# ScalarE's table loads written by hand, two reciprocals of a gate made one, and a Gelu moved back

## The chip, the cores and the metric

The kernel runs on the eight cores of one Trainium2 chip, two dies of four cores. Cores 0 to 3 compute the first batch element, cores 4 to 7 the second. No core sends anything to another: each computes the first layer of its batch element in full, then its own 256 of the 1024 rows of the second layer. The metric is the device time of the slowest core. Before the change three runs gave 319.59, 320.39 and 320.87 us, median 320.39.

## The reference

Two layers on x of shape (2, 1024, 128). Each adds to x an attention and a feed-forward network of the normalised x. The part that the change touches is the gating of the first layer's attention (one head of width 128), between the projections and the scores:

```python
xn = layernorm(x)                                  # twice: once outside, once inside
q, k = l2norm(xn @ Wq), l2norm(xn @ Wk)            # rows of length 1
clock = softplus(xn @ clock_W + clock_b)
q, k = rope(q), rope(k)
gj = -softplus(xn @ gate_W + gate_b)
gj_cumprod = exp(clip(cumsum(gj, axis=1), -60, 50))
q = q * gj_cumprod
k = k / (gj_cumprod + 1e-8)
p = xn @ p_W + p_b
p_exp = exp(p - max(p, axis=1)) * clock
p_cum = cumsum(p_exp, axis=1)
q = q / (p_cum + 1e-8)
k = k * p_exp
w = softmax(mask(q @ k.T / sqrt(128)))             # 1024 x 1024, causal
out = w @ v
```

Beside it the first layer's feed-forward network is a chain of four wide products of width 512: `silu(x W1) * (x W2)`, `gelu(. H1)`, `gelu(. H2)`, `. W3`. Then come a Gelu network behind the attention, and the second layer: attention with 16 heads of width 8 twice, and eight experts.

## The kernel before

The program is written engine by engine, each with its own list of instructions; semaphores (`S[...]`) are the only order between them. `link(...)` makes an engine wait for the instruction that it has just issued. The 1024 rows (columns, once transposed) of the first layer are worked in two blocks of 512 (`BLK`), called 0 and 1.

TensorE's work of the first layer is cut into units: `z` (first products of the feed-forward network, read by a Silu on ScalarE and a product on VectorE), `h1` and `h2` (hidden products, each of 8 recorded matmul pieces of 512 columns, L796, and read by a Gelu), `y`, `qk`, `gate`, `clock`, `p`, `v`, `turn` (transposes of q and k after the rope, copied by ScalarE). `EARLY` lists those ahead of the first scores, `BESIDE[qt]` those beside score row `qt` of the attention, and `unit_banks` gives each unit PSUM banks in turn; a unit waits until the last reader of its bank is done. All engines go through the same lists.

The gating of a block runs so. VectorE takes the absolute value of gate and clock (`tmp`, `tmp2`). ScalarE makes softplus of them with Exp and Ln (`gate_exps`, `gate_logs`, L1336 to L1345), and Exp of p less its maximum. VectorE then does `decay` (cumulative sum of the gate, clipped), ScalarE `decay_exp`, VectorE `weights` (p times clock, its cumulative sum, plus 1e-8, reciprocal, L493 to L498), `gate_queries` (L500 to L507) and `gate_keys` (reciprocal of the decay plus 1e-8, L511 to L514). Block 0 does it ahead of the first scores. Block 1 does it beside rows 0 to 2 of the attention: `rope` and `decay` beside row 0, `weights` and `gate_queries` beside row 1, `gate_keys` beside row 2, since row 4 is the first that needs block 1.

For score row `qt` TensorE makes the scores (L910), VectorE their maximum (`peak`, L541), ScalarE the Exp with its sum (`exps_0`, L1378), TensorE transposes the result (L922), ScalarE copies it (`probs_turned`, L1385), TensorE weighs the values (L932), VectorE keeps the quotient (L550). The scores of row `qt + 1` are written only when the Exp of row `qt` has read its own.

ScalarE's function tables are loaded automatically: the compiler puts a load ahead of each activation whose function is not in the loaded set. Exp and Ln come from two sets there. Four activations of one element (`warm`) make it load a set early. GpSimd makes the inverse norms of the q and k rows (L1552, L1553), and later masks and sums. SyncE issues the loads; it also writes the turned row maxima of the second layer's attention (`m_t`) into the query slots, each group with a semaphore of its own in `m_loaded`.

## Time and profile before

| | |
|---|---|
| runs | 319.59, 320.39, 320.87 us |
| profiled execution | 322.56 us, its slowest core's span 320.8 us |
| spans of cores 0 to 3 | 320.8, 320.4, 320.6, 320.7 us |
| spans of cores 4 to 7 | 317.6, 319.7, 317.8, 316.9 us |
| TensorE busy | 295.2 us (92%), weight loads 168.2 us |
| VectorE busy | 195.7 us (61%) |
| ScalarE busy | 202.6 us (63%) |
| GpSimd busy | 44.7 us (14%) |
| chain that ended last | TensorE 58%, VectorE 20%, ScalarE 13%, unexplained 4%, GpSimd 3% |

The profile is that of core 0, the slowest. "Busy" is the time in which an engine had an instruction in work. Matmul ends are modelled, so TensorE's busy time says that it had work, not that it ran at its peak. A row names engine, line, operation and the tensors; "idle before <- releaser" in brackets is how long the engine stood still ahead of it, and which instruction ended that. Most SBUF tensors of the gating (`zg`, `zp`, `zc`, `q_t`, `tmp` and so on) are parts of one tensor and appear as `big`; the hidden layers appear as `we`, the softmax rows and the normalised q and k as `qk`.

### The profile page before, as it was taken

Reading aid. Unit: us, or ns where it says so; the run is one execution under the profiler, and the core shown is the slowest. Engines: PE = TensorE matmul, PEld = TensorE weight load, DVE = VectorE, ACT = ScalarE, POOL = GpSimd, SP = SyncE. Lnnn points to the kernel's source line nnn. Section 1 sums busy time; section 2 is a strip of 40 time slices with the busy share of each in tenths; the row PEclk is TensorE's granted clock in tenths of the full one; section 3 lists DMA queues with packets and bytes.
Section 4 is the critical chain, followed back from the end, with each engine's and each line's share of the span. In section 5 each row is a group of like instructions: output and inputs, shape, how many; then the busy total and the mean of one; then the engine's idle time right before and its main releaser. Section 6 shows DMA issues by size and latency. Waiting matters only on the chain.

```text
span 320.8 us, 4778 instructions; the slowest of 8 cores (316.9 to 320.8 us)
## 1 busy us (share of the span) xinstructions
PE 295.2 (92%) x1754; PEld 168.2 (52%) x1768; DVE 195.7 (61%) x358; ACT 202.6 (63%) x374; POOL 44.7 (14%) x83
## 2 busy tenths in 40 slices
PE   7999989978999998998979899999999899989993
PEld 3455444526445565786634345443444444459993
DVE  4868694996806302343897485788888993514214
ACT  2568975894346438324477765667768799984433
POOL 0191030000003204201422610101100101000000
PEclk9998899999999999998899999999999999999889
DMA  6987403000000200044000081110100000000000
GB/s 140 337 240 17 113 0 98 0 2 0 0 0 6 94 0 1 2 137 127 0 0 0 1 258 41 20 13 2 22 4 2 2 1 3 0 2 1 2 0 16
DMA packets 11367, 13.67 MB, mean 43 GB/s; under 512 B 5192, under 2 KB 8272, under 8 KB 10960
## 3 DMA queue, kind: packets, MB, share of 16 engines
q1 hardware_dynamic: 11344, 13.37, 16.6%
q8 instruction: 14, 0.23, 0.3%
q14 instruction: 9, 0.07, 0.1%
HBM read 12.86 MB, written 0.46 MB: 42 GB/s over the span
## 4 chain that ended last, share of the span: by engine, by line
PE 58%; DVE 20%; ACT 13%; issue 4%; POOL 3%; DMA 1%; ACTq 0%; DVEq 0%; POOLq 0%
PE ps L796 9%; PE ps L1076 7%; PE ps L1098 6%; PE ps L1112 6%; ACT qk L1478 5%; PE ps L1181 5%; PE ps L1231 5%; PE ps L803 4%; DVE neg_m L628 3%; PE ps L1002 3%; PE ps L868 2%; PE ps L910 2%; DVE big L498 2%; DVE big L511 2%; PE ps L932 2%
## 5 line engine op out<-in xcount | busy, mean ns | idle before, releaser
L628 DVE TENSOR_REDUCE neg_m<-ps 128x1 f32<-128x1024 f32 x64 | 75.8, 1220 | 18.1 <-PE ps L1076 17.8
L1478 ACT ACTIVATE qk<-ps 128x512 f32<-128x512 f32 (+1 forms) x128 | 73.0, 600 | 17.6 <-PE ps L1098 17.0
L796 PE MATMUL ps<-we,wf 128*128 128x512 f32 x128 | 59.6, 612 | 1.2 <-ACT we L1280 1.2
L796 PEld LDWEIGHTS ps<-we,wf 128*128 128x128 f32 x128 | 24.0, 196 | 27.9 <-issue 27.0
L1098 PE MATMUL ps<-qslot,kslot 128*128 128x256 bf16 x128 | 24.4, 275 | 1.3 <-issue 1.3
L1098 PE MATMUL ps<-qk,kslot 128*128 128x256 bf16 x128 | 23.0, 275 | 0.4
L1513 ACT ACTIVATE qk<-ps,cols 128x256 f32<-128x256 f32 x32 | 12.9, 472 | 14.2 <-PE ps L1181 14.2
L1098 PEld LDWEIGHTS ps<-qslot,kslot 128*128 128x128 bf16 x128 | 10.2, 97 | 20.4 <-ACT qk L1478 8.4
L1112 PE MATMUL ps<-qk,wf 128*32 128x256 f32 x256 | 20.5, 391 | 0.0
L1076 PE MATMUL ps<-kslot,qk 128*128 128x512 bf16 x58 | 17.8, 380 | 1.7 <-DVE neg_m L628 1.1
L1076 PE MATMUL ps<-kslot,qslot 128*128 128x512 bf16 x57 | 17.4, 380 | 1.4 <-ACT kslot L1426 0.9
L1181 PE MATMUL ps<-stage_t,we 128*128 128x256 f32 x64 | 17.8, 415 | 0.0
L752 DVE SCALAR_TENSOR_TENSOR stage<-ps,gates,stage 128x128 f32<-128x128 f32 x14 | 4.3, 346 | 21.6 <-PE ps L1231 21.6
L789 PE MATMUL ps<-big,wf 128*128 128x512 f32 x32 | 15.3, 604 | 2.2 <-issue 1.9
L1231 PEld LDWEIGHTS ps<-we,qk 128*128 128x128 f32 x128 | 16.6, 205 | 0.4
L1231 PE MATMUL ps<-we,qk 128*128 128x128 f32 x128 | 16.7, 289 | 0.0
L541 DVE TENSOR_REDUCE nm<-ps 128x1 f32<-128x128 f32 (+7 forms) x8 | 6.1, 758 | 16.5 <-PE ps L912 16.5
L1098 PEld LDWEIGHTS ps<-qk,kslot 128*128 128x128 bf16 x128 | 9.7, 98 | 10.5 <-ACT qk L1478 5.1
L1002 PE MATMUL ps<-big,we 128*128 128x512 bf16 x47 | 12.8, 382 | 1.5 <-DVE big L583 1.0
L1181 PEld LDWEIGHTS ps<-stage_t,we 128*128 128x128 f32 x64 | 12.1, 205 | 2.4 <-issue 0.4
L1426 ACT ACTIVATE kslot<-ps,cst 128x512 bf16<-128x512 f32 x16 | 10.9, 686 | 3.8 <-PE ps L1002 3.7
L1592 POOL CAST m_split<-neg_m 128x8 bf16<-128x8 f32 x8 | 1.5, 190 | 83.5 <-DVE neg_m L628 83.5
(244 smaller groups left out, 482.0 us busy)
## 6 DMA issues: line engine op xcount, KB each, us to landing
we<-in_L_ffn_We SPq DMA_DIRECT2D x2, 1024.0 KB, 7.6
wf<-in_wf SPq DMA_DIRECT2D x1, 1280.0 KB, 17.0
rot<-in_rot SPq DMA_DIRECT2D x1, 1024.0 KB, 12.6
wf<-in_wf SPq DMA_DIRECT2D x1, 1024.0 KB, 15.3
w<-in_w SPq DMA_DIRECT2D x1, 960.0 KB, 10.1
we<-in_sel_k SPq DMA_DIRECT2D x1, 768.0 KB, 5.4
we<-in_sel_q SPq DMA_DIRECT2D x1, 768.0 KB, 5.4
w<-in_w SPq DMA_DIRECT2D x1, 580.0 KB, 19.2
```

Source lines behind the costliest of these rows:

```text
L628: v.tensor_reduce(neg_m[:, g % 2, at:at + 1], pair, AX.X, ALU.max, negate=True).then_inc(S["ring_free"], 1)
L789: ins = mm(ps[:, b, :], wf[:, WF[w] + fc * P:WF[w] + (fc + 1) * P], xn_t[:, blk(n)], start=True, stop=True)
L796: ins = mm(ps[:, bank, :], wf[:, at:at + P], src[:, blk(fc)], start=fc == 0, stop=fc == FC - 1)
L803: ins = mm(ps[:, bank, tile(j)], src[:, fc * BLK + j * P:fc * BLK + (j + 1) * P], weights[:, fc * D:(fc + 1) * D], start=fc == 0, stop=fc ...
L1002: ins = mm(ps[:, bank, :], sel_k[:, at:at + P], k_parts[:, part, blk(s)], start=part == 0, stop=part == PARTS - 1)
L1076: ins = mm(ps[:, bank + f, :], qslot[a][:, own_slot(h), tile(qt)], kslot[a][:, h // 2, blk(f)], start=True, stop=True)
L1098: ins = mm(ps[:, score_bank(n), pair * OWN:(pair + 1) * OWN], kslot[a][:, h // 2, tile(s)], qslot[a][:, own_slot(h), :], start=True, stop= ...
L1112: ins = mm(ps[VW * i:VW * (i + 1), 7, 0:OWN], va[a][:, s, GH * (g % GROUPS) + i, :], probs_of(a, step, (i % 2) * 2 * OWN + (i // 2) * OWN, ...
L1181: ins = mm(ps[:, 2 * (e % 2) + half, m * OWN:(m + 1) * OWN], we1[:, at:at + P], o1_t, start=True, stop=True)
L1231: ins = mm(ps[:, bank, tile(j)], qk[:, e % 2, fc * OWN + j * P:fc * OWN + (j + 1) * P], we2[:, at:at + D], start=fc == 0, stop=fc == FC - 1)
L1478: fn(probs_of(a, step, par * 2 * OWN, 2 * OWN), ps[:, score_bank(n), :], ACT.Exp, scale=HEAD_SCALE[a]).then_inc(S["probs_done"], 1)
L1513: fn(qk[:, e % 2, fc * OWN:(fc + 1) * OWN], ps[:, 2 * (e % 2) + fc // 2, (fc % 2) * OWN:(fc % 2 + 1) * OWN], ACT.Gelu, bias=col("be1", e * ...
```

## The change

- ScalarE loads its tables by hand (`table(name)`, which issues a load only if another set is loaded), and Exp and Ln come from one set. The four `warm` activations go. Each hand load stands where `table` is called, ahead of the waits that follow it.
- The Exps and Lns of the two blocks are ordered anew: block 0's Exps ahead of the copies that scale q and k, its Lns behind the copy of `p`; block 1's behind the Exps of p.
- The two reciprocals of a block become one: VectorE forms the sum of p_cum and 1e-8, and of the decay and 1e-8 (`offset`), multiplies them and takes one reciprocal (`inverses`). GpSimd meanwhile multiplies the decay by `offset`, and p_exp times clock by the sum (`products`). Queries are multiplied by the first product and the inverse, keys by the second and the inverse. GpSimd has `products(0)` ahead of the inverse norms of block 1.
- Beside row 1 of the attention, block 1's `gate_queries` is replaced by `inverses`; `gate_queries` and `gate_keys` both come beside row 2.
- On ScalarE, the Gelu of the last `h2` unit of block 0 moves behind the Exp of row 2 and the copy of row 1; the copies of block 1's q and k, which stood ahead of that Gelu, stay ahead of the Exp. In block 0 a third Gelu of `h1` now comes ahead of block 1's sums of squares.
- The eight semaphores `m_loaded` become two with larger counts.

The diff, cut to its core:

```diff
+TABLES = dict(exp=6, gelu=10, silu=18, sqrt=3)
...
+        offset = qk2[:, 1, 0:BLK], tmp[:, BLK:2 * BLK]
+        inverse = qk2[:, 1, BLK:2 * BLK], tmp2[:, BLK:2 * BLK]
...
-        m_loaded = [sem(f"m_loaded{g}") for g in range(ALL_G)]
+        m_loaded = [sem(f"m_loaded{g}") for g in range(2)]
...
                 link(v.tensor_tensor_scan(tmp2[:, at], ones, zp[:, at], before(tmp2, b), ALU.mult, ALU.add))
-                link(v.tensor_scalar(zc[:, at], tmp2[:, at], 1e-8, None, ALU.add))
-                link(v.reciprocal(zc[:, at], zc[:, at]))
+                v.tensor_scalar(zc[:, at], tmp2[:, at], 1e-8, None, ALU.add).then_inc(S["sums_ready"], 1)
+
+            def inverses(b):
+
+                dve.wait_ge(S["decay_exp"], b + 1)
+                v.tensor_scalar(offset[b], zg[:, blk(b)], 1e-8, None, ALU.add).then_inc(S["offsets_ready"], 1)
+                dve.wait_ge(S["sums_ready"], b + 1)
+                dve.wait_ge(S["offsets_ready"], b + 1)
+                link(v.tensor_tensor(inverse[b], zc[:, blk(b)], offset[b], ALU.mult))
+                link(v.reciprocal(inverse[b], inverse[b]))
 
             def gate_queries(b):
                 at = blk(b)
-                dve.wait_ge(S["decay_exp"], b + 1)
-                link(v.scalar_tensor_tensor(out=zc[:, at], in0=zg[:, at], scalar=1.0 / math.sqrt(D), in1=zc[:, at],
+                dve.wait_ge(S["products_ready"], 2 * b + 1)
+                link(v.scalar_tensor_tensor(out=zg[:, at], in0=zg[:, at], scalar=1.0 / math.sqrt(D), in1=inverse[b],
                                             op0=ALU.mult, op1=ALU.mult))
                 dve.wait_ge(S["q_kept"], b + 1)
-                v.tensor_tensor(q_t[:, at], q_t[:, at], zc[:, at], ALU.mult)
-                link(v.tensor_scalar(zg[:, at], zg[:, at], 1e-8, None, ALU.add))
+                v.tensor_tensor(q_t[:, at], q_t[:, at], zg[:, at], ALU.mult)
 
             def gate_keys(b):
                 at = blk(b)
-                link(v.reciprocal(zg[:, at], zg[:, at]))
-                link(v.tensor_tensor(zg[:, at], zp[:, at], zg[:, at], ALU.mult))
+                dve.wait_ge(S["products_ready"], 2 * b + 2)
+                link(v.tensor_tensor(zp[:, at], zp[:, at], inverse[b], ALU.mult))
                 dve.wait_ge(S["k_kept"], b + 1)
-                v.tensor_tensor(k_t[:, at], k_t[:, at], zg[:, at], ALU.mult).then_inc(S["qk_gated"], 1)
+                v.tensor_tensor(k_t[:, at], k_t[:, at], zp[:, at], ALU.mult).then_inc(S["qk_gated"], 1)
...
             weights(0)
+            inverses(0)
             gate_queries(0)
...
-            beside = {0: (rope, decay), 1: (weights, gate_queries), 2: (gate_keys,), 3: (lambda n: add_biases(0),),
+            beside = {0: (rope, decay), 1: (weights, inverses), 2: (gate_queries, gate_keys), 3: (lambda n: add_biases(0),),
...
+            def table(name):
+
+                if name != loaded[0]:
+                    nc.scalar.add_instruction(mybir.InstLoadActFuncSet(
+                        name=nc.get_next_instruction_name(), act_func_set_id=TABLES[name], ins=[], outs=[]))
+                    loaded[0] = name
...
             units(parts("z", 0, 2))
             square_sums(0)
             units([("p", 0, 0)])
+            gate_exps(0)
             unit_rows(0)
             units([("p", 1, 0)])
-            for s in range(2):
-                gate_exps(s)
+            gate_logs(0)
             act.wait_ge(S["pm_ready"], 1)
             for s in range(2):
                 fn(zp[:, blk(s)], zp[:, blk(s)], ACT.Exp, bias=pm[:, 2:3]).then_inc(S["p_exp"], 1)
-            link.wait()
-            for s in range(2):
-                gate_logs(s)
+            gate_exps(1)
+            gate_logs(1)
             units([("v", 0, 0), ("v", 1, 0), ("turn", 0, 0)])
             decay_exp(0)
-            units(parts("h1", 0, 0, 2))
+            units(parts("h1", 0, 0, 3))
             square_sums(1)
-            units(parts("h1", 0, 2))
+            units(parts("h1", 0, 3))
...
             for qt in range(KT - 2):
                 if qt == 1:
                     decay_exp(1)
-                    units(BESIDE[qt][0])
+                    units(BESIDE[qt][0][:1])
                 exps_0(qt + 1)
                 if qt != 1:
                     units(BESIDE[qt][0])
                 probs_turned(qt)
+                if qt == 1:
+                    units(BESIDE[qt][0][1:])
                 units(BESIDE[qt][1])
...
+            def products(b):
+
+                pool.wait_ge(S["offsets_ready"], b + 1)
+                g.tensor_tensor(zg[:, blk(b)], zg[:, blk(b)], offset[b], ALU.mult).then_inc(S["products_ready"], 1)
+                pool.wait_ge(S["sums_ready"], b + 1)
+                g.tensor_tensor(zp[:, blk(b)], zp[:, blk(b)], zc[:, blk(b)], ALU.mult).then_inc(S["products_ready"], 1)
+
+            row_sizes(0)
+            products(0)
+            row_sizes(1)
+            products(1)
```

## Rows read from the trace of the kernel before

**Rows 1.** Spans of the two dies, in us, and mean granted TensorE clock.

```profile
die 0 (median of its cores): 320.7 us, clock 0.971
die 1 (median of its cores): 317.7 us, clock 0.991
```

**Rows 2.** By stage, core 0: window, length, busy PE/PEld/DVE/ACT/POOL, clock, DMA, GB/s.

```profile
22.00:52.00 30.00, 28.82 (x85) 14.71 (x85) 25.29 (x32) 24.93 (x61) 6.11 (x5) 0.91 0.47 63
52.00:84.00 32.00, 27.74 (x109) 15.01 (x108) 25.23 (x36) 20.88 (x30) 0.00 (x0) 1.00 0.00 1
84.00:135.00 51.00, 49.08 (x197) 27.90 (x196) 14.83 (x43) 25.79 (x33) 9.60 (x9) 1.00 0.05 16
```

**Rows 3.** Chain that ended last, core 0: start us, us, what.

```profile
74.07 1.28 ACT L1275
...
78.26 3.36 DVE big L511
```

**Rows 4.** TensorE by time, core 0: start us, us, instruction, [idle before].

```profile
27.62 8.58 PE L796 MATMUL ps<-we,wf 128*128 128x512 f32 x16
...
47.10 3.67 PE L796 MATMUL ps<-we,wf 128*128 128x512 f32 x8 [0.87 <-ACT we L1280]
...
51.09 0.49 PE L910 MATMUL ps<-big 128*128 128x128 f32 x2 [0.31 <-DVE big L514]
...
68.28 0.71 PE L932 MATMUL ps<-big,rot 128*128 128x128 f32 x4 [1.74 <-ACT rot L1385]
...
79.79 1.96 PE L789 MATMUL ps<-big,wf 128*128 128x512 f32 x4 [0.82 <-issue]
...
81.58 0.83 PE L932 MATMUL ps<-big,rot 128*128 128x128 f32 x6
...
83.12 1.35 PE L910 MATMUL ps<-big 128*128 128x512 f32 x4 [0.71 <-DVE big L514]
...
84.53 7.10 PE L796 MATMUL ps<-we,wf 128*128 128x512 f32 x16
```

**Rows 5.** ScalarE by time, core 0.

```profile
25.59 2.17 ACT L1332 ACTIVATE qk<-ps,rn 128x128 f32<-128x128 f32 x8 [2.02 <-POOL rn L1553]
...
38.52 1.28 ACT L1349 ACT_TABLE_LOAD   x1
...
69.54 0.69 ACT L1275 ACTIVATE stage<-ps,cols 128x512 f32<-128x512 f32 x1
```

**Rows 6.** VectorE by time, core 0.

```profile
35.56 0.69 DVE L486 SCALAR_TENSOR_TENSOR big<-big 128x512 f32<-128x512 f32 x1 [2.42 <-ACT big L1345]
...
40.59 0.43 DVE L497 TENSOR_SCALAR big<-big 128x512 f32<-128x512 f32 x1
...
41.05 3.35 DVE L498 RECIPROCAL big<-big 128x512 f32<-128x512 f32 x1
...
45.16 0.69 DVE L506 TENSOR_TENSOR big<-big 128x512 f32<-128x512 f32 x1
```

**Rows 7.** GpSimd's instructions by form, core 0: busy us, mean ns.

```profile
L1581 POOL TENSOR_TENSOR big<-big 128x256 f32<-128x256 f32 x3 | 2.2, 723 | 0.3
L1593 POOL TENSOR_TENSOR m_rest<-neg_m,m_split 128x8 f32<-128x8 f32 x8 | 1.6, 202 | 0.8 <-POOL m_split L1592 0.2
```

**Rows 8.** Two GpSimd lines, core 0: ns min/median/max, first and last start.

```profile
L1558 POOL TENSOR_SCALAR rot<-w,cst x4: 603/706/1107, 102.9 to 105.2; 128x128 f32<-128x128 f32 x4
L1552 POOL TENSOR_SCALAR nrm<-ss x2: 242/650/1057, 23.2 to 45.2; 128x8 f32<-128x8 f32 x2
```

**Rows 9.** TensorE by time, core 4.

```profile
46.05 3.67 PE L796 MATMUL ps<-we,wf 128*128 128x512 f32 x8 [2.12 <-ACT we L1280]
50.75 0.49 PE L910 MATMUL ps<-big 128*128 128x128 f32 x2 [1.03 <-DVE big L514]
```

**Rows 10.** TensorE by stretch, core 0: window, length, busy, clock, DMA, GB/s.

```profile
26.00:32.00 6.00, 6.00 (x23) 0.81 0.81 17
155.00:160.00 5.00, 4.91 (x25) 0.82 0.00 0
```

More of the change, by code:

```diff
@@ L248, in build @@
         sm = sb("sm", [P, 4])
+        offset = qk2[:, 1, 0:BLK], tmp[:, BLK:2 * BLK]
+        inverse = qk2[:, 1, BLK:2 * BLK], tmp2[:, BLK:2 * BLK]
         one_col = sb("one_col", [P, 1])
         zeros = stage_t[:, 0, 0:BLK // 2].bitcast(BF16)
-        warm = sb("warm", [P, 1])[:, :]
         eps0 = sb("eps0", [P, 1])[:, :]
@@ L297, in build @@
             "p_psum clock_psum v_kept ss_ready rn_ready qk_scaled rope_ready rope_t_psum zg_kept zp_kept zc_kept q_kept k_kept "
-            "pm_ready logs_ready p_exp decay_ready decay_exp qk_gated "
+            "pm_ready logs_ready p_exp decay_ready decay_exp sums_ready offsets_ready products_ready qk_gated "
             "vw_psum vw_kept fold_psum fold_kept "
@@ L632, in keep_turned @@
                 if g >= 2:
-                    dve.wait_ge(m_loaded[g - 2], 32)
+                    dve.wait_ge(m_loaded[g % 2], 32 * (g // 2))
                 bank = ring_bank()
@@ L1090, in key_scores @@
                 if s == par == 0:
-                    pe.wait_ge(m_loaded[g], 32)
+                    pe.wait_ge(m_loaded[g % 2], 32 * (g // 2 + 1))
                 if n >= 2:
@@ L1251, in _ @@
             fn = nc.scalar.activation
+            loaded = [None]
+            def table(name):
[3 more added lines that the diff above has]
+                    loaded[0] = name
             def root(s, n, ready="var_ready"):
+                table("sqrt")
                 act.wait_ge(S[ready], n)
@@ L1271, in unit @@
                     m = FC * n + k
+                    table("silu")
                     act.wait_ge(S["z_ready"], m + 1)
@@ L1276, in unit @@
                 elif kind == "h1":
+                    table("gelu")
                     if n and k == 0:
@@ L1281, in unit @@
                 elif kind == "h2":
+                    table("gelu")
                     if n and k == 0:
@@ L1290, in unit @@
                 elif kind == "m1":
+                    table("gelu")
                     act.wait_ge(S["m1_ready"], FC * n + k + 1)
@@ L1296, in units @@
                     unit(*u)
+            table("sqrt")
             act.wait_ge(S["consts"], 1)
-            fn(warm, eps0, ACT.Sqrt)
             for s in range(2):
@@ L1310, in _ @@
                 root(s, 2 + s + 1)
-            fn(warm, eps0, ACT.Silu)
+            table("silu")
             xn_turned(1)
@@ L1337, in gate_exps @@
                 at = blk(s)
+                table("exp")
                 act.wait_ge(S["sizes_ready"], 2 * (s + 1))
@@ L1343, in gate_logs @@
                 at = blk(s)
+                table("exp")
+                link.wait()
                 fn(tmp[:, at], tmp[:, at], ACT.Ln, bias=1.0)
@@ L1347, in decay_exp @@
             def decay_exp(s):
+                table("exp")
                 act.wait_ge(S["decay_ready"], s + 1)
@@ L1373, in exps_0 @@
             def exps_0(qt):
+                table("exp")
                 act.wait_ge(S["peak_ready"], qt + 1)
@@ L1437, in _ @@
                 units(several)
-            fn(warm, eps0, ACT.Sqrt)
+            table("sqrt")
             norm_turned(0)
@@ L1450, in _ @@
             values(1)
-            fn(warm, eps0, ACT.Exp)
+            table("exp")
             fill_slots(FIRST_SLOTS, len(SLOTS))
@@ L1505, in _ @@
                         beside[KT * g + s]()
+            table("gelu")
             for e in range(EXP):
@@ L1514, in _ @@
                        ACT.Gelu, bias=col("be1", e * FC + fc)).then_inc(S["up_done"], 1)
-            fn(warm, eps1, ACT.Sqrt)
+            table("sqrt")
             for j in range(OT):
@@ L1549, in _, with row_sizes @@
             pool.wait_ge(S["consts"], 5)
-            for s in range(2):
+            def row_sizes(s):
                 pool.wait_ge(S["ss_ready"], s + 1)
@@ L1684, in _ @@
                         "p u (k q) -> p (u k) q", q=P), m_t[par * PARTS * GH:(par + 1) * PARTS * GH, g % 2, :]
-                        ).then_inc(m_loaded[g], 16)
+                        ).then_inc(m_loaded[g % 2], 16)
                 if g == 0:
```

## The prediction

> **What bounds the kernel now.** I read the cores first [rows 1]: no core waits for another, so the time is that of the slowest, and here it is one of die 0, 3 us behind die 1 at a lower granted clock. Then the busy time by stage [rows 2]: all edited work starts between 23 and 84 us. From 22 to 52 TensorE is busy 28.8 of 30 us, from 52 to 84 27.7 of 32, from 84 to 135 49.1 of 51. So the edits lie on VectorE and ScalarE, but TensorE is nearly full beside them. What they can win is TensorE's waiting, not their own length. The chain of waits [rows 3] runs through VectorE from 35.6 us: decay, weights, a reciprocal of 3.36 us, gated queries, a second reciprocal, gated keys, then TensorE's first score tile (L910) at 51.09. It comes back to the same lines for block 1 between 66 and 83 us, with a Silu and its table load (74.07) in the middle. The TensorE rows [rows 4] say how much that chain holds up. On core 0 the matmuls of `h2` (L796) run until 50.77, so that the first score tile waited only 0.31 us for the gated keys. At 68.28 it waited 1.74 for the softmax copy, at 83.12 it waited 0.71 for block 1's gated keys, and beside these 1.80 in four pieces of 0.22 to 0.82, the largest at 79.79, mostly for PSUM banks that Silus and VectorE's products release. In all 4.3 us of waits stand between 51 and 84.
>
> **Tables.** Each of the 22 loads before 140 us takes 1.28 us [rows 3, 5]. Three go: the Ln load (33.08), the Exp load behind it (38.52), and one in block 1, as the q/k copies, the softmax row and its copy now come ahead of the Gelu of `h2`, which then needs only one switch from Exp and one to Silu. The hand loads stand ahead of their waits. The first Exp load moves into the 2.02 us in which ScalarE waited for GpSimd before 25.59: 1.28 for the load and 1.04 for two Exps of 0.52 end at about 26.0, 0.43 after that wait ended, so rope starts 0.4 late. The logs of block 0 are then ready at about 29.9. The decay of block 0 no longer waits for them (2.42 us, [rows 6]) but for VectorE's own rope, and starts at 33.5 for 35.56: 2.0 earlier. The four small warming activations (0.20 each) lay in waits; nothing. The copies of block 1's q and k come first as before. What is really moved is a Gelu, by about 1 us later (65.3 to 66.3): it releases a bank for the second `z` of block 1, which also waits for the Silu behind it, so that costs nothing. The Silu itself comes 1.2 to 1.3 earlier (69.5 to 68.3), which removes TensorE's wait of 1.74, but the next term takes its place.
>
> **One reciprocal for two.** Per block VectorE loses a reciprocal (3.35 + 0.04) and gains a product of 0.69 + 0.04 [rows 6]; the sum with 1e-8 (0.43), the scaled product and the two products of 0.69 stay. That is 2.66 us. GpSimd gets two products of 128x512 per block. The nearest rows are 202 ns for 8 columns and 722 for 256 [rows 7]: 2.1 ns a column, so 1.26 us each, 2.5 for both, an estimate from these. Their cover is VectorE's product and reciprocal, 4.1 us for the first and 5.5 for the second. Bounds: nothing up to 2.7 each, which is twice that; beyond it VectorE waits for all of the excess. I take 0. In block 1, four more VectorE steps lie between, and the cover is over 9 us.
>
> GpSimd and VectorE disturb each other when both read: one of four equal GpSimd products took 1107 ns instead of 603, and a scalar step of 8 columns 1057 instead of 242, both beside a VectorE product of two SBUF tensors [rows 8]. No row has VectorE losing more than 0.1. The Trainium skill (SBUF — State Buffer, Who interferes with whom) says that a two-input VectorE instruction and a reading GpSimd one take one interface in turn, whole instructions, the first to start winning. The trace agrees as far as GpSimd loses. Here VectorE's step starts about 0.03 us after the one that it waits for (41.05 behind 41.02, [rows 6]), GpSimd 0.08 after VectorE's end (101.19 behind 101.11), so VectorE should win, and GpSimd's products run beside the reciprocal.
>
> Behind the products GpSimd has the inverse norms of block 1, which it started at 45.18. The products end by about 43. Nothing is late; the bound is +0.4 if its first small step is held by VectorE's last products, and the copies that use it (ending at 50.2) would still be done when `h2` is. SyncE: the table of eight semaphores becomes two with larger counts; no instruction, no DMA and no wait is added or moved on its queue.
>
> **The sum, core by core.** Block 0: gated keys at about 46.4 instead of 51.03 (2.0 + 2.66). But TensorE is in `h2` until 50.77 and each next matmul is recorded some 0.15 before the modelled end, so the score tile moves from 51.09 to 50.63: **0.45**. The other 4.2 us are hidden by the matmuls; that is what covers them, and on a core without that cover they would pay. On core 4 [rows 9] TensorE waited 2.12 us for a Gelu, then 1.03 for the gated keys. There the Gelus no longer queue behind the table loads, `h2` runs from 44.75 to 48.4, and the term is 2.4. Block 1, first half: the chain from decay to the peak of score row 3 loses the scaled product, the query product and the key sum (0.72 + 0.61 + 0.45) and gains the key sum 0.34 and the product 0.73: **0.71**, and the Silu and the first two `z` units follow by that. Second half: before, reciprocal, product, product, 4.81 from 78.26 to 83.07; after, 0.73 + 0.61 + 0.73 + 0.69 = 2.76, so 2.05 less. But TensorE's last `z` and the weighing before the score tile end at 82.41, so it can only start 0.86 before 83.12: **0.86**. Sum 2.0 us on die 0, 4.0 on the cores of die 1. From 84.5 to 126.6 TensorE goes from matmul to matmul with only 0.3 of waits, each behind its own Gelu, so the shift passes to the end. Against its own time the profiled execution would go from 322.56 to 320.6. It is 2.17 above the median of the runs, and 1.76 of its time lies outside the span; a median run thus has a span of some 318.6, between the two dies. As the slowest core counts I add little to die 0's term and take 2.2: 320.39 - 2.2 = **318.2 us**.
>
> On die 0 nearly all of it is the reciprocal's: with the tables alone I expect at most 0.4.
>
> **Rivals.**
> 1. *Hidden or given back.* The path is TensorE's, and what it gains before 84 it waits for later, or one more bank wait fills the place of those that go (0.71 or 0.86 fails). For: 4.2 of 4.7 us are already hidden in block 0, and the second half's limit was within 0.9. Then 0.5 to 1.3 is left: 319.5.
> 2. *GpSimd first at the interface.* If it starts its product before VectorE's, VectorE stands for 1.26, for both products 2.5. In block 0 of die 0 the slack of 4.2 swallows that, in block 1 it is on the chain: 2.2 - 1.3 = 0.9 gained, 319.5; with both products 320.7. Against it are the start delays above.
> 3. *TensorE's clock, the slower side.* In core 0 the granted clock was 0.81 from 26 to 38 us and from 145 to 160, between the two levels of 1.2 and 2.4 GHz; 16 matmul pieces of L796 then took 8.58 (from 27.62) instead of 7.10 [rows 4, 10]. Both falls came with a busy TensorE, and the change makes it busier between 50 and 84 (87% to some 93%). If that starts another stretch at 0.81, every us of matmuls costs 0.21. It eats the gain from 10.5 us of it on, and makes the kernel measurably slower from 18 us on; with 22 us, 4.6 - 2.2 = +2.4: 322.8. Against: from 84 to 135, with 96% busy, it was at 1.00. By the Trainium skill (TensorE: Matmul & The Clock Gate, Seeing it yourself) a current limit takes a whole die to 13/16 while several of its cores run dense matmuls, as long as the load lasts; the value agrees (0.81), the lasting does not (1.00 from 84 to 135).
> 4. *The change doesn't do what it says.* If the three loads stay in some form, VectorE's chain still gives die 0 most of its 2.0. If Exp from the set that it shares with Ln were slower, or its load longer than 1.28, ScalarE would pay it everywhere: 0.1 more on each of seven loads ahead of softmax rows gives back 0.7, and then 319 to 321.
>
> **How the numbers follow.** Forecast 62%: 316.4 (all cores like die 1) to 318.9. Rival 1: 16%. Rival 2: 9%. Rival 3: 7%. Rival 4: 6%. A measurement of this kernel tells about 0.5% from no change: faster is under 318.8, slower over 322.0. Faster gets the forecast less its edge and a little of rival 1: 0.62. Slower is rival 3 and a part of 4: 0.08. Same: 0.30. The range runs from 316.3 to 320.6, as it must take in rivals 1 and most of 2, and leaves out the clock.
>
> **What would show it.** Right: three table loads fewer before 140 us (19 for 22); decay of block 0 at 33.5; gated keys at about 46.4 and the first score tile at 50.6 on die 0, near 48.3 on die 1; one reciprocal of 3.35 per block; block 1's score tile at 81.1; GpSimd's products at 1.2 to 1.9 us, starting behind VectorE's. Wrong: TensorE waits beyond 84 that were not there, a VectorE gap ahead of its product of the two sums, a granted clock under 1.00 between 50 and 140, or GpSimd's products over 4 us together.

## The result, and the profile after

The changed kernel took 316.90 us (median of 4 runs, 315.51 to 317.23), the kernel before on the same chip 320.4 (319.59 to 320.87). The ratio is 0.9884, 95% interval 0.9853 to 0.9915: faster by 1.2%, or 3.5 us. Run again beside the experiments it took 316.57, ratio 0.9873 (0.9854 to 0.9892).

> The changed kernel itself, to have it on the same chip as the others. Theory: GpSimd starts its first product 0.02 us ahead of VectorE's product of the two sums, which then takes 1.79 us instead of 0.69 in both blocks; block 1's first half therefore gains nothing, block 0 gains 3.3 us at full clock and the second half of block 1 0.87. Expected 316.9 us, 1.1% under the kernel before. Rival (the whole difference is TensorE's granted clock, by chance higher in the changed kernel's runs): then the runs of the kernel before, taken beside it here, show the same spans where their clock is the same.

In the cores view of the profiled execution (316.80 us) six cores end near 313.0 and two at 315; these two set the time. The columns are span and mean granted TensorE clock; the counterpart is [rows 1].

```profile
core 0: 312.9 us, clock 1.000
...
core 2: 315.0 us, clock 0.992
...
core 6: 314.9 us, clock 0.992
```

The stage view of core 2, against [rows 2]: from 22 to 52 us TensorE is now busy 29.13 us, and its granted clock is 1.00, where that of core 0 before fell to 0.81 [rows 10].

```profile
core 2: us, PE busy (x) PEld busy (x) DVE busy (x) ACT busy (x) POOL busy (x), PEclk, DMA share, GB/s
22.00:52.00 30.00, 29.13 (x95) 15.17 (x94) 23.56 (x33) 23.59 (x60) 8.39 (x7) 1.00 0.25 65
52.00:84.00 32.00, 27.73 (x112) 15.33 (x111) 26.32 (x39) 20.52 (x29) 2.94 (x2) 1.00 0.00 1
```

TensorE's timeline on core 2, against [rows 4, 9]. L809 was L796 (`h1`, `h2`), L923 was L910 (scores), L802 was L789 (`z`).

```profile
26.86 7.03 PE L809 MATMUL ps<-we,wf 128*128 128x512 f32 x16
...
44.23 3.67 PE L809 MATMUL ps<-we,wf 128*128 128x512 f32 x8 [0.87 <-ACT we L1304]
47.74 0.38 PE L923 MATMUL ps<-big 128*128 128x128 f32 x2
...
69.49 3.84 PE L816 MATMUL ps<-wf,we 128*128 128x128 f32 x32 [1.66 <-DVE we L452]
```

The first score tile stands at 47.74 for 50.6 to 51.6 before, and waits for nothing. VectorE's timeline on core 2, against [rows 6]:

```profile
33.22 0.69 DVE L491 SCALAR_TENSOR_TENSOR big<-big 128x512 f32<-128x512 f32 x1
...
39.11 1.79 DVE L510 TENSOR_TENSOR qk<-big,qk 128x512 f32<-128x512 f32 x1
40.94 3.35 DVE L511 RECIPROCAL qk<-qk 128x512 f32<-128x512 f32 x1
...
46.38 0.69 DVE L526 TENSOR_TENSOR big<-big 128x512 f32<-128x512 f32 x1
...
63.47 1.79 DVE L510 TENSOR_TENSOR big<-big 128x512 f32<-128x512 f32 x1
```

The decay starts 2.3 us earlier and there is one reciprocal per block. But the product of the two sums (L510) takes 1.79 us, where such a product takes 0.69. GpSimd's timeline on core 2 shows what may hold it up, and an experiment below tests it: its product started 0.02 us ahead of VectorE's in both blocks.

```profile
39.09 1.27 POOL L1591 TENSOR_TENSOR big<-big,qk 128x512 f32<-128x512 f32 x1 [13.39 <-DVE qk L507]
40.32 1.71 POOL L1593 TENSOR_TENSOR big<-big 128x512 f32<-128x512 f32 x1
...
63.45 1.27 POOL L1591 TENSOR_TENSOR big<-big 128x512 f32<-128x512 f32 x1 [19.21 <-DVE big L507]
```

Two places serve as marks below: the start of the first score tile (block 0's end), and of row 4's scores, the first that need block 1. Both are medians over the eight cores of the profiled execution, in us. The fourth column is the median span, over the runs that the table uses, of those cores whose mean granted clock was above 0.993. In the traces of the changed kernel and of those built on it, just the cores at or below 0.993 have a fall of their clock between 155 and 165 us; for the kernels with falls during `h2` as well the column parts the cores less sharply. Three executions in which one die ran at a mean granted clock of 0.82 to 0.94 (349.91 and 353.35 us of the reciprocal alone, 359.99 of the kernel before) are left out of it.

| kernel | first score tile | row 4 | span, such cores | time (ratio, 95%) |
|---|---|---|---|---|
| before | 51.27 | 83.19 | 317.3 | 320.54 (0.9991, 0.9976 to 1.0007) |
| changed | 47.51 | 79.00 | 313.1 | 316.90 (0.9884, 0.9853 to 0.9915) |
| tables alone | 48.58 | 80.62 | 314.9 | 318.55 (0.9940, 0.9927 to 0.9952) |
| reciprocal alone | 51.20 | 82.69 | 315.4 | 320.32 (0.9990, 0.9976 to 1.0004) |
| changed, Gelu back | 47.64 | 79.14 | 313.2 | 317.18 (0.9890, 0.9867 to 0.9913) |
| changed, old order on ScalarE | 47.91 | 79.50 | 313.7 | 317.01 (0.9898, 0.9876 to 0.9921) |
| changed, products on VectorE | 47.56 | 79.16 | 313.4 | 316.87 (0.9884, 0.9858 to 0.9909) |
| changed, VectorE's product first | 47.60 | 78.01 | 312.2 | 315.36 (0.9838, 0.9822 to 0.9854) |
| that, and Silu first | 47.97 | 77.05 | 310.8 | 314.33 (0.9806, 0.9780 to 0.9832) |
| that, and ones filled later | 47.86 | 76.94 | 309.5 | 311.65 (0.9731, 0.9705 to 0.9758) |
| changed, ones filled later | 47.57 | 79.06 | 311.8 | 314.21 (0.9803, 0.9785 to 0.9821) |
| before, ones filled later | 51.12 | 83.10 | 316.0 | 318.33 (0.9934, 0.9918 to 0.9950) |

From the kernel before to the changed one, block 0 brings 3.76 us at the first mark and block 1 another 0.43 by the second. Counted instead from the first matmul of `h1` (at 26.86 on core 2), which takes out the different starts of the cores, the first score tile comes 20.88 us later on every core of the changed kernel. In the kernel before it was 24.05 on a core that kept its clock and 24.4 to 24.6 on one that fell, with the tables alone 21.9, with the reciprocal alone 22.9 and 24.4 to 24.6. From row 4 on everything is passed through, down to the waits of 0.32 us at 98.6 and 1.50 at 124.5. The same 4.2 us stand at the end of the cores that keep their clock (317.3 to 313.1).

### The profile page after: what moved, and what is told of

The parts are those of the page before. It is cut to its first block, busy times and chain, and to the rows that moved or that the text cites. A ratio compares the mean times of both kernels' runs of the same rounds, so it can differ in the third digit from the quotient of the medians.

```text
span 315.0 us, 4777 instructions; the slowest of 8 cores (312.8 to 315.0 us)
## 1 busy us (share of the span) xinstructions
PE 289.0 (92%) x1754; PEld 163.9 (52%) x1768; DVE 193.0 (61%) x358; ACT 198.4 (63%) x366; POOL 50.1 (16%) x87
## 4 chain that ended last, share of the span: by engine, by line
PE 71%; DVE 13%; ACT 9%; issue 3%; DMA 2%; SPq 0%; ACTq 0%; DVEq 0%
PE ps L809 14%; PE ps L1089 7%; PE ps L1111 6%; PE ps L1125 6%; ACT qk L1510 6%; PE ps L1194 5%; PE ps L816 5%; PE ps L1244 4%; PE ps L802 4%; PE ps L1015 3%; DVE neg_m L641 3%; PE ps L945 2%; PE ps L881 2%; PE ps L923 2%; DMA cst<-in_consts 2%
## 5 line engine op out<-in xcount | busy, mean ns | idle before, releaser
L809 PE MATMUL ps<-we,wf 128*128 128x512 f32 x128 | 57.6, 595 | 1.2 <-ACT we L1304 1.2
L809 PEld LDWEIGHTS ps<-we,wf 128*128 128x128 f32 x128 | 23.3, 190 | 26.6 <-issue 25.8
L1111 PE MATMUL ps<-qslot,kslot 128*128 128x256 bf16 x128 | 24.4, 275 | 1.3 <-issue 1.3
L802 PE MATMUL ps<-big,wf 128*128 128x512 f32 x32 | 15.3, 604 | 2.6 <-issue 2.6
L1194 PE MATMUL ps<-stage_t,we 128*128 128x256 f32 x64 | 16.4, 389 | 0.0
L1244 PEld LDWEIGHTS ps<-we,qk 128*128 128x128 f32 x128 | 15.3, 192 | 0.3
L1244 PE MATMUL ps<-we,qk 128*128 128x128 f32 x128 | 15.4, 275 | 0.0
L1015 PE MATMUL ps<-big,we 128*128 128x512 bf16 x47 | 13.8, 408 | 1.5 <-DVE big L596 1.0
```

Source lines behind the costliest of these rows:

```text
L802: ins = mm(ps[:, b, :], wf[:, WF[w] + fc * P:WF[w] + (fc + 1) * P], xn_t[:, blk(n)], start=True, stop=True)
L809: ins = mm(ps[:, bank, :], wf[:, at:at + P], src[:, blk(fc)], start=fc == 0, stop=fc == FC - 1)
L1015: ins = mm(ps[:, bank, :], sel_k[:, at:at + P], k_parts[:, part, blk(s)], start=part == 0, stop=part == PARTS - 1)
L1111: ins = mm(ps[:, score_bank(n), pair * OWN:(pair + 1) * OWN], kslot[a][:, h // 2, tile(s)], qslot[a][:, own_slot(h), :], start=True, stop= ...
L1194: ins = mm(ps[:, 2 * (e % 2) + half, m * OWN:(m + 1) * OWN], we1[:, at:at + P], o1_t, start=True, stop=True)
L1244: ins = mm(ps[:, bank, tile(j)], qk[:, e % 2, fc * OWN + j * P:fc * OWN + (j + 1) * P], we2[:, at:at + D], start=fc == 0, stop=fc == FC - 1)
```

## The experiments

**The two halves of the change, each alone.** The first has the tables and the order on ScalarE, with both reciprocals; the second has the single reciprocal and GpSimd's products, with ScalarE as before. Both keep the two semaphores `m_loaded`. The pieces show one place of each.

```diff
+            gate_exps(0)
             unit_rows(0)
...
+            gate_logs(0)
```

```diff
-            beside = {0: (rope, decay), 1: (weights, gate_queries), 2: (gate_keys,), 3: (lambda n: add_biases(0),),
+            beside = {0: (rope, decay), 1: (weights, inverses), 2: (gate_queries, gate_keys), 3: (lambda n: add_biases(0),),
```

> Tables and ScalarE's order alone; VectorE's two reciprocals per block as before, GpSimd without products. My prediction said at most 0.4 us (320.0), as TensorE at 0.81 of its clock covers block 0. Theory now, for cores at full clock: decay starts at 33.2, the gated keys are ready at 48.6 and the first score tile starts there instead of 50.75; block 1 is as before, so the tile of score row 4 moves by 2.0 as well: about 318.4 us. Rival (ScalarE's tables carry everything, VectorE's products nothing): 316.9.

> One reciprocal and GpSimd's products alone; ScalarE with automatic loads and the order of before. My prediction said some 2.0 us (318.4) on a core at 0.81. Theory now: block 0's gated keys win 2.66 less the 1.10 for which VectorE is held, but TensorE is held by Gelus behind table loads until 49.7, so the first score tile wins 1.1; block 1's first half loses 0.39, its second wins 0.87: 1.6 in all, 318.8 us. If the two parts add up, this and the tables' gain make the whole 3.5.

Tables alone: 318.55 us, so they bring 1.9 in the time and 2.6 at row 4, and the "at most 0.4" of the prediction is refuted. Reciprocal alone: 320.32, no difference that can be told. Where its 1.6 us went is seen on TensorE, ahead of the first score tile. First core 0, which kept its clock, then core 4 of the same execution:

```profile
45.72 3.67 PE L810 MATMUL ps<-we,wf 128*128 128x512 f32 x8 [2.39 <-ACT we L1294]
49.23 0.38 PE L924 MATMUL ps<-big 128*128 128x128 f32 x2
```

```profile
46.37 5.24 PE L810 MATMUL ps<-we,wf 128*128 128x512 f32 x8 [2.38 <-ACT we L1294]
51.44 0.38 PE L924 MATMUL ps<-big 128*128 128x128 f32 x2
```

The granted clock of these two cores from 44 to 52 us (columns: stretch, length, TensorE busy, granted clock, DMA share, GB/s):

```profile
44.00:52.00 8.00, 6.28 (x17) 1.00 0.28 98
```

```profile
44.00:52.00 8.00, 5.63 (x12) 0.79 0.30 98
```

TensorE stands for 2.39 us until a Gelu lets the second part of `h2` start, since all Gelus still queue behind the table loads. On six of eight cores its clock then falls (the mean of 0.79 lies between the levels of 1.2 and 2.4 GHz), eight matmuls take 5.24 us for 3.67, and the first score tile stands at 50.9 to 52.1 instead of 49.2 to 49.4. The time has a second part: in the seven of its ten runs that took over 320 us the slowest core had a mean granted clock of 0.986 or 0.987, lower than any core of this trace (0.992), while the other three took 319.1 to 319.4. Where these cores lost more clock no trace shows.

**The kernel before, once more.** Is its die 0, at 0.81 from 26 to 38 us [rows 10], how it always runs?

> The kernel before, run against itself, for the spans and clocks of its cores. Theory: 320.4 us, and the stretches at a granted clock near 0.8 come with its long waits of TensorE: wherever TensorE stands over 2 us for a Gelu ahead of h2's second part (46.35 on core 6 of the profile before, 5.37 us for eight matmuls), some cores fall to half clock behind it and others do not, so that score tile 0 stands between 49.5 and 51.1 us from core to core. Rival: the stretch at 0.81 of die 0 between 26 and 38 us was a chance of that one execution, and here all cores run at 1.00 throughout and end near 318.6 us of span, in which case the changed kernel's 3.5 us are not the clock's in any part.

It is not: in this execution no core is below 1.00 in that stretch. But six of eight fall behind the same wait of 2.39 us. Core 0, and after it core 4, which did not fall (its first row is the start of `h1`):

```profile
46.05 5.26 PE L796 MATMUL ps<-we,wf 128*128 128x512 f32 x8 [2.39 <-ACT we L1280]
51.15 0.39 PE L910 MATMUL ps<-big 128*128 128x128 f32 x2
```

```profile
27.43 7.03 PE L796 MATMUL ps<-we,wf 128*128 128x512 f32 x16
...
46.79 3.67 PE L796 MATMUL ps<-we,wf 128*128 128x512 f32 x8 [2.39 <-ACT we L1280]
51.48 0.49 PE L910 MATMUL ps<-big 128*128 128x128 f32 x2 [1.01 <-DVE big L514]
```

Here the fall costs only 0.4 to 0.6 us of its 1.6, since a core that keeps its clock waits 1.01 us for the gated keys instead. That is why the single reciprocal alone brings so little. It takes away the wait for the gated keys, and behind that stands TensorE's own slow stretch, which only earlier Gelus remove. With the tables the wait for the Gelu is 0.87 us, no core falls there, and on top of them the reciprocal is worth 318.55 - 316.57 = 2.0 in the time, 1.6 at row 4.

**Shared set or new order?** The changed kernel, with the work of the first stage in the order of before.

```diff
-            gate_exps(0)
             unit_rows(0)
...
-            gate_logs(0)
+            for s in range(2):
+                gate_exps(s)
...
-            units(parts("h1", 0, 0, 3))
+            units(parts("h1", 0, 0, 2))
```

> The changed kernel with Exp and Ln in one table set, but with ScalarE's work of the first stage in the order of before: both gate Exps behind both copies of p, both logs behind both Exps, two Gelus of h1 ahead of the squares. Theory (the order brings about 1 us of the 3.5 at score tile 0, the shared set and the single reciprocal the rest): the decay starts at about 34.3 us on VectorE instead of 33.2, the gated keys end at about 48.2 instead of 47.1, score tile 0 stands 0.5 to 0.7 us later (TensorE is done at 47.7 in the changed kernel, so part is covered), 317.2 us. Rival: the order is worth nothing, since the rope ahead of the decay sets its start: 316.6 us. Other rival: h1's Gelus come late, TensorE waits over 2 us ahead of h2's second part and its clock falls behind that wait on most cores: 318 us and more.

VectorE and TensorE on core 4:

```profile
34.25 0.69 DVE L491 SCALAR_TENSOR_TENSOR big<-big 128x512 f32<-128x512 f32 x1 [1.00 <-ACT big L1374]
```

```profile
44.19 3.67 PE L809 MATMUL ps<-we,wf 128*128 128x512 f32 x8 [0.87 <-ACT we L1304]
48.16 0.49 PE L923 MATMUL ps<-big 128*128 128x128 f32 x2 [0.30 <-DVE big L526]
```

The decay waits 1.00 us again, the first score tile is 0.40 later at the median, and the cores that keep their clock end at 313.7 for 313.1. The order is worth 0.4 to 0.6 us. The wait for the Gelu is 0.87 in both: what shortened it is the shared set, with its two table loads fewer in block 0.

**The Gelu of row 1 put back.**

```diff
-                    units(BESIDE[qt][0][:1])
+                    units(BESIDE[qt][0])
...
-                if qt == 1:
-                    units(BESIDE[qt][0][1:])
```

> The changed kernel with the Gelu of h2(0,3) left where it stood, ahead of row 1's copies, at one table load more. Theory: 316.6 us, no difference: Silu of z(1,0) comes 1.28 us later (a table load), at about 66.4, and VectorE's product with it can't start before 68.68, where VectorE ends the gate's second reciprocal. So TensorE's wait of 1.66 us ahead of the first matmuls of y stays at 1.66. Rival: the load lies on ScalarE's path to the last Exps of row 1 and costs up to its 1.28 us, 317.9 us; then score tile 4 stands 1.3 us later.

317.18 us beside 316.57 and 316.90 for the changed kernel, with runs that overlap (316.45 to 317.36 and 315.25 to 317.23), and 313.2 beside 313.1 on the cores that keep their clock. TensorE on core 0:

```profile
64.40 0.71 PE L945 MATMUL ps<-big,rot 128*128 128x128 f32 x4 [1.75 <-ACT rot L1415]
...
66.45 1.96 PE L802 MATMUL ps<-big,wf 128*128 128x512 f32 x4 [0.42 <-issue]
69.06 3.84 PE L816 MATMUL ps<-wf,we 128*128 128x128 f32 x32 [0.66 <-DVE we L452]
```

TensorE's waits change places, other than expected: 1.75, 0.42 and 0.66 us, 2.83 in all, where core 0 of the changed kernel has 1.44 and 1.65, 3.09 in all. `y` starts at 69.06 beside 69.15, as it waits for VectorE's product behind the long reciprocal in both. Moving the Gelu is worth nothing by itself.

**Who holds up VectorE's product?** Two kernels. In one GpSimd starts only when VectorE's product is done; in the other VectorE makes both products itself, behind its reciprocal.

```diff
-                link(v.tensor_tensor(inverse[b], zc[:, blk(b)], offset[b], ALU.mult))
+                v.tensor_tensor(inverse[b], zc[:, blk(b)], offset[b], ALU.mult).then_inc(S["inverses_started"], 1)
+                dve.wait_ge(S["inverses_started"], b + 1)
...
-                pool.wait_ge(S["offsets_ready"], b + 1)
+                pool.wait_ge(S["inverses_started"], b + 1)
```

```diff
                 link(v.reciprocal(inverse[b], inverse[b]))
+                v.tensor_tensor(zg[:, blk(b)], zg[:, blk(b)], offset[b], ALU.mult).then_inc(S["products_ready"], 1)
+                v.tensor_tensor(zp[:, blk(b)], zp[:, blk(b)], zc[:, blk(b)], ALU.mult).then_inc(S["products_ready"], 1)
```

> The changed kernel, but GpSimd starts its products only when VectorE's product of the two sums is done, so that VectorE is first at the shared interface. Theory (the 1.10 us is a wait at the interface): that product takes 0.69 instead of 1.79, GpSimd's two products of 1.27 and some 1.3 to 1.7 still end within the reciprocal of 3.35, and block 1's chain is 1.1 us shorter: 315.8 us. In block 0 TensorE is the next, 0.3 at most. Rival (the product is slow for its operands' place, not for GpSimd): it stays at 1.79 and the time at 316.9. Second rival: GpSimd, started 0.8 later, comes late and VectorE waits for it: over 317.

> The changed kernel with the two products of each half of the gate on VectorE behind its reciprocal, and none on GpSimd. Theory (GpSimd's products slow VectorE's own product by 1.10 us in each block): VectorE's product of sums is back at 0.69 us, the two products cost VectorE 2 x 0.73 = 1.46, so its chain is 0.36 us longer than with GpSimd in each block: block 1 gives 0.36, block 0 part of it, 316.9 to 317.2 us. Rival: the move to GpSimd is worth its full 1.46 us in each block, since the longer product has another cause: then VectorE's product of sums stays at 1.79 here too, and the time is 318.0 or more.

VectorE's timeline on core 2, first with its product ahead, then with all products on it:

```profile
39.61 0.69 DVE L510 TENSOR_TENSOR qk<-big,qk 128x512 f32<-128x512 f32 x1
40.34 3.35 DVE L512 RECIPROCAL qk<-qk 128x512 f32<-128x512 f32 x1
```

```profile
39.20 0.69 DVE L510 TENSOR_TENSOR qk<-big,qk 128x512 f32<-128x512 f32 x1
39.92 3.35 DVE L511 RECIPROCAL qk<-qk 128x512 f32<-128x512 f32 x1
43.31 0.69 DVE L512 TENSOR_TENSOR big<-big,qk 128x512 f32<-128x512 f32 x1
43.92 0.68 DVE L513 TENSOR_TENSOR big<-big 128x512 f32<-128x512 f32 x1
```

In both the product is back at 0.69 us, so it was GpSimd's that cost it 1.10. With VectorE first, GpSimd's two products run beside the reciprocal and take 1.27 and 1.28 us. With VectorE first, the stretch between the two marks shrinks from 31.49 to 30.41 us, by those 1.10, and the time is 315.36. In block 0 nothing is gained, since TensorE is the later one there. The products on GpSimd as written are worth almost nothing: on VectorE they cost 1.21 us (43.31 to 44.52, where the next step starts) and save 1.10, and 316.87 is the changed kernel's own time. The price of 0.36 per block that was expected for it came out as 0.11.

**Silu first.** In addition ScalarE takes the Silu of block 1's first `z` ahead of the Gelu, and VectorE its product ahead of the reciprocal. The edit moves a second Silu too, that of block 1's second `z` (`BESIDE[2][0][:1]`): it now comes ahead of row 3's Exp instead of behind it. The pieces leave out the lines that keep each unit from being worked twice.

```diff
-            beside = {0: (rope, decay), 1: (weights, inverses), 2: (gate_queries, gate_keys), 3: (lambda n: add_biases(0),),
+            beside = {0: (rope, decay), 1: (weights, lambda n: units(*BESIDE[1][1]), inverses), 2: (gate_queries, gate_keys), 3: (lambda n: add_biases(0),),
...
-                    units(BESIDE[qt][0][1:])
-                units(BESIDE[qt][1])
+                    units(BESIDE[1][1] + BESIDE[1][0][1:] + BESIDE[2][0][:1])
```

> The kernel in which GpSimd waits for VectorE's product, and with it: ScalarE takes Silu of z(1,0) ahead of the Gelu of h2(0,3), and VectorE takes the product with that Silu ahead of the gate's second reciprocal instead of behind it. Theory: in block 1 the path runs through TensorE's wait for that product ahead of the matmuls of y (1.66 us in the changed kernel, 0.55 left when GpSimd waits); gone, it brings 0.5 to 1.2 us, 314.2 to 314.9 us. Rival: VectorE's reciprocal and the maxima of row 3 come as much later (the product costs 0.8 us on VectorE), and score tile 4 stands where it stood: 315.4 us or up to 0.8 more.

VectorE on core 0, then TensorE, then ScalarE with the second Silu and row 3's Exp:

```profile
64.10 0.75 DVE L452 SCALAR_TENSOR_TENSOR we<-ps,cols,stage 128x512 f32<-128x512 f32 x1 [0.80 <-ACT stage L1300]
...
65.29 0.69 DVE L510 TENSOR_TENSOR big<-big 128x512 f32<-128x512 f32 x1
```

```profile
67.94 3.73 PE L818 MATMUL ps<-wf,we 128*128 128x128 f32 x32
```

```profile
68.14 0.69 ACT L1300 ACTIVATE stage<-ps,cols 128x512 f32<-128x512 f32 x1 [0.77 <-PE ps L804]
...
70.33 0.69 ACT L1410 ACTIVATE qk<-ps,nm 128x512 f32<-128x512 f32 x1 [0.20 <-DVE nm L555]
```

`y` waits for nothing now, and between the marks 29.08 us are left of 30.41. The time is 314.33, 1.0 less. Beside core 2 of the kernel with VectorE's product first, 0.72 of the 1.33 us come between the first score tile and `y` (20.65 us there, 19.93 here). The other 0.6 come between `y` and row 4 (9.74 and 9.15), behind the second Silu; no run has either move alone. The reciprocal ends 1.3 us later (69.36 on this core, 68.03 on that one, with first score tiles at 48.01 and 48.23). It gave nothing back: the path did not run through it.

**A fill moved, to see whether GpSimd holds up VectorE elsewhere.** In the trace of the kernel just shown (core 4), VectorE converts halves of keys and queries to bf16 while GpSimd fills the second value tile with ones. VectorE first, then GpSimd:

```profile
147.12 0.43 DVE L597 CAST big<-stage 128x512 bf16<-128x512 f32 x1
...
150.76 1.68 DVE L597 CAST big<-stage 128x256 bf16<-128x256 f32 x1
```

```profile
148.79 3.51 POOL L1614 MEMSET big<- 128x4096 bf16 x1 [10.60 <-DVE big L605]
```

```diff
-            pool.wait_ge(S["conv_scaled"], 1)
-            g.memset(va[1], 1.0).then_inc(S["values_set"], 1)
-
             pool.wait_ge(S["m2_ready"], BLOCKS)
             pool.wait_ge(S["conv_scaled"], 2)
             g.memset(words(qslot[1]), 0.0).then_inc(S["slots_set"], 1)
+            g.memset(va[1], 1.0).then_inc(S["values_set"], 1)
```

> The kernel with Silu first, and with it GpSimd's filling of the second value tile with ones (128x4096, 3.51 us, 148.8 to 152.3) put behind the filling of the second query slots, instead of beside VectorE's split of keys and queries. Theory: GpSimd's work on SBUF holds up certain operations of VectorE (the gate's product of sums took 1.79 us instead of 0.69), and the cast of 128x256 that takes 1.68 us at 150.76, where one of 128x512 takes 0.43 at 147.12, is one of them: it falls to 0.3, TensorE's waits of 0.65 and 0.98 us ahead of the first key slots shrink by 1.4 together, and the time is 312.9 us, or less if fewer cores fall to half clock between 155 and 165 us. Rival: the cast is slow for another reason (it stays at 1.68, 314.3 us), or the fill moved behind slows what stands there instead (the maxima of the scores, 1.14 us each, up to three of them).

VectorE on core 7 of this kernel, then TensorE, then GpSimd:

```profile
151.56 0.29 DVE L597 CAST big<-stage 128x256 bf16<-128x256 f32 x1
```

```profile
154.35 0.81 PE L1017 MATMUL ps<-big,we 128*128 128x512 bf16 x3 [0.50 <-DVE big L598]
```

```profile
156.49 3.51 POOL L1616 MEMSET big<- 128x4096 bf16 x1
```

The cast takes 0.29 us, the cores end at 309.5 instead of 310.8, and the time is 311.65, 2.7 less. The other half of that goes with the clock, as the last pair shows. It has this edit alone, on the changed kernel and on the kernel before.

> The changed kernel with nothing else altered than the filling of the second value tile with ones, put behind the filling of the second query slots. Theory: the cast of 128x256 falls from 1.68 to 0.29 us, TensorE's waits between 150 and 160 us shrink by 1.4 in all, no core falls to half clock between 155 and 165 us any more, and the slowest core is one of the undisturbed ones, 313.7 - 1.4 = 312.3 us of span: 314.1 us. Rival: the missing falls of clock belonged to the rest of the previous kernel (Silu first, GpSimd waiting), not to the filling: then one or two cores still fall, each run's slowest core is one of them at 313.6 us, and the time is 315.3 us.

> The kernel before with nothing else altered than the same filling put behind. Theory (if the falls of clock between 155 and 165 us go here too, the pair of this run and of the changed kernel with the same edit gives the change's own worth without them): the slowest undisturbed core of before stands at 318.1 us of span, less 1.4, and with what lies around it 318.5 us; the pair then differs by 4.2 to 4.4 us, against the 3.5 to 3.9 that the two kernels as given differ by. Rival: in the kernel before, the early falls of clock set the slowest core, and the pair differs by 3.5 or by over 5 us.

314.21 and 318.33 us. On the changed kernel the edit takes 1.3 us from each core that kept its clock (313.1 to 311.8) and 2.4 to 2.7 from the time, since no core is left that falls between 155 and 165 us. In the changed kernel as given, 10 of 64 cores in its 8 timed runs did so, going by their mean granted clock (0.993 or less). The stage view of its profiled execution from 155 to 165 us, of core 2 and of core 0:

```profile
core 2: us, PE busy (x) PEld busy (x) DVE busy (x) ACT busy (x) POOL busy (x), PEclk, DMA share, GB/s
155.00:160.00 5.00, 2.50 (x15) 1.12 (x14) 4.45 (x8) 2.71 (x6) 2.06 (x2) 0.97 0.01 2
160.00:165.00 5.00, 5.00 (x17) 1.96 (x16) 3.50 (x3) 2.90 (x4) 0.00 (x0) 0.68 0.00 0
```

```profile
155.00:160.00 5.00, 2.51 (x14) 1.18 (x15) 4.34 (x9) 2.88 (x5) 1.80 (x1) 1.00 0.01 2
160.00:165.00 5.00, 5.00 (x25) 2.27 (x24) 5.00 (x5) 3.80 (x6) 0.00 (x0) 1.00 0.00 0
```

In the first TensorE works off 17 recorded pieces from 160 to 165 us, in the second 25. In this execution a core that falls ends 1.9 us later (314.9 and 315.0 for some 313.0; 314.5 to 315.4 over the eight runs), and the slowest core counts: the two of the eight runs in which no core fell took 315.25 and 315.51 us, the others 316.46 to 317.23. The pair with the later fill is free of it and differs by 4.12 us. That is what the change is worth where no such fall is drawn.

## Why the prediction was right and wrong

316.9 us lies in the range of 316.3 to 320.6 and on the side that was given 62%, but 1.3 below the 318.2, and two terms of the sum missed in opposite directions.

- **Three table loads fewer** (19 for 22) and the decay at 33.5: held; it starts at 33.22. That order and set split it as 1.0 of 2.3 us was not in the text.
- **Block 0, 0.45 us on die 0 and 2.4 on die 1: mis-sized; it measured 3.76.** The step that failed is "TensorE is in `h2` until 50.77". It took one execution, with die 0 at 0.81 from 26 to 38 us, for the kernel's habit. In the second trace of the kernel before, no core is slow there, and TensorE waits 2.39 us for a Gelu (0.87 of it stays in the changed kernel) and another 1.01 for the gated keys, or runs `h2` at a fallen clock instead. From the first matmul of `h1` to the score tile that left 3.2 to 3.7 us to gain, where the prediction had 0.31 of slack. Its own row showed 0.87 us of waiting for a Gelu ahead of that part of `h2` [rows 4]. On die 1 [rows 9] it saw both waits, 2.12 and 1.03, but let `h2`'s second part start at 44.75; it starts at 44.23 and earlier. Its gated keys at 46.4 came at 47.07, still ahead of TensorE.
- **"With the tables alone at most 0.4": failed**, 1.9 us (2.7 at the first score tile). The Gelus behind the loads held TensorE, not only the decay.
- **The reciprocal as the main part on die 0: failed.** Alone it brings nothing that can be told (0.999), on top of the tables 2.0.
- **Block 1, first half, 0.71: failed; it cost 0.33** (from the first score tile to the maxima of row 3, 21.46 us on core 4 of the first trace before, 21.79 on core 0 after). The 0.71 was near for VectorE's own instructions, but the product of sums took 1.10 more.
- **VectorE first at the interface: failed in both blocks.** The prediction compared start delays from two other places, 0.03 against 0.08 us. Here both engines wait for the same instruction, the decay plus 1e-8 (L507), and GpSimd started 0.02 ahead. The rule of the Trainium skill (SBUF — State Buffer, Who interferes with whom) that such instructions take turns whole held, with the outcome of rival 2. Its price was put at 1.26 and measured 1.10. "No row has VectorE losing more than 0.1" did not hold in its own trace either: on core 0 of the kernel before, a cast of 128x256 took 1.20 us (1.68 on core 4) beside a fill of GpSimd's, for 0.29 where the fill is moved.

```profile
159.11 1.20 DVE L582 CAST big<-stage 128x256 bf16<-128x256 f32 x1
```

```profile
156.65 3.51 POOL L1567 MEMSET big<- 128x4096 bf16 x1 [11.37 <-DVE big L590]
```

- **Block 1, second half, 0.86: held** (0.87: from those maxima to row 4, 10.57 us on core 4 before and 9.70 on core 0 after).
- **GpSimd's products cost nothing by their length: held**; 1.27 us where 1.26 was estimated, the second 1.71 in the changed kernel and 1.28 with VectorE first, and no gap on VectorE before it uses them.
- **The Gelu moved costs nothing: held.** Putting it back changes nothing either. The semaphores' price of nothing was tried by no kernel of its own.
- **The clock on the slower side (rival 3): did not come.** No die in the traces of the changed kernel shows a stretch at 0.81. What the clock did do was in no part of the text: single cores fall between 155 and 165 us. The two kernels as given differ by 3.5 and 3.9 us, for 4.1 without it.
- **Passed on to the end (rival 1): held**, with 4.2 us at row 4 and at the end of the span.

The errors, 3.3 us too little in block 0, 1.1 too much in block 1, and some 0.6 lost to the falls at 155 us, left the total within 1.3. That it came so near, and that the range held, is in part luck: the errors ran against each other.

## What to carry to other kernels

Read the same wait on every core and in a second execution before calling an engine full: a busy TensorE at a reduced clock hides waits that the next run will show. When work goes to GpSimd, look which VectorE operation starts within a tenth of a microsecond of it, and order the two by a semaphore if VectorE's is on the path. In a kernel whose slowest core counts, a wait that makes single cores lose their clock costs more than its length.

## What the runs showed of the hardware

- **A GpSimd fill held up a cast, but not its neighbour.** The cast of 128x256 to bf16 took 1.68 us beside the fill and 0.29 without it; it ended 0.14 after the fill. A product of two SBUF tensors with a scalar, 0.75 us at 149.49, ran beside the same fill undisturbed. By the Trainium skill (SBUF — State Buffer, Who interferes with whom) a cast can use both port pairs of VectorE and then waits out a whole GpSimd instruction, while an instruction with two inputs is disturbed by GpSimd's reads only. Both rows agree.
- **A reciprocal was not disturbed** by GpSimd's products: 3.35 us with both of them beside it (VectorE first) and with neither (products on VectorE).
- **TensorE's clock fell behind short waits, and not on every core.** Behind a wait of 2.38 to 2.41 us ahead of `h2`'s second part, the granted clock fell in 6 of 8 cores of one execution of the kernel before, in 6 of 8 with the reciprocal alone and in 3 of 8 of the kernel before with the later fill. In the first trace of the kernel before it fell on one of the four cores that waited 2.06 to 2.15 us there. Behind waits of 0.87 there it fell on none. With waits of 0.66, 0.98 and 0.87 us between 155 and 160 us, the mean clock tells of a fall on 10 of 64 cores of the changed kernel's runs. With the first wait gone and the second at 0.50, it tells of none on 32 cores, and of none on 40 with the other edits. What decides between the cores is open.
- **The 0.81 stretch of a whole die** [rows 10] came back in none of the later traces. The Trainium skill (TensorE: Matmul & The Clock Gate, Seeing it yourself) ties it to several cores of a die running dense matmuls; TensorE was as dense in the later traces, with the clock at 1.00.
